# Attention scores formed twice, the second time with the keys on the partitions, and the output weighted by fp32 products

### What is the reference?

```python
g_x = maxpool2x2(conv1x1(x, Wg, bg)).reshape(B, Ci, -1)      # B 4, C 128, Ci 64, 48 x 48 pixels
phi_x = maxpool2x2(conv1x1(x, Wp, bp)).reshape(B, Ci, -1)    # 576 keys
theta_x = conv1x1(x, Wt, bt).reshape(B, Ci, -1)              # 2304 queries
f = jnp.einsum('bcn,bcm->bnm', theta_x, phi_x)
a = jax.nn.softmax(f, axis=-1)
y = jnp.einsum('bnm,bcm->bcn', a, g_x).reshape(B, Ci, H, Wd)
x1 = batchnorm_train(conv1x1(y, Ww, bw), gamma, beta) + x    # mean and variance over all four images
...
# second layer: a 3x3 convolution gives offsets and masks, nine bilinear samples
# for each pixel, a 3x3 convolution of the samples, batch norm with fixed statistics, relu
```

### What was edited?

The row maxima still come from scores with the queries on the partitions, formed now with the high half of theta alone. The negated maxima are turned into a row by three matmuls and copied into row 0 of `theta_lo`, where `phi` has a row of ones. The scores are then formed once more with the keys on the partitions, five blocks of 128 keys and 384 queries, and ScalarE takes the exponential straight from them. The last key block overlaps the one before it, and the weights of the repeated keys are zero. 15 fp32 products per unit, each with 65 columns (g and a column of ones), give y and its denominator with queries on the partitions, and VectorE divides. Three fp32 products per unit collect y's sum and product sum, from which the mean and variance follow by one matmul with W. Only the six units of the own image are turned back and multiplied by W. The diff, cut to its core (long removed stretches, seen in the kernel above, are left out):

```diff
 assert TABLE_ENDS[-1] == TT
 TROWS = PW + TT * CH
 TAPS = CHUNKS * KK
...
+SIDE_PLAN = {}
+for b in range(1, B):
+    for i in range(UPI):
+        SIDE_PLAN[UPI * (b - 1) + i // 2, (1, 3)[i % 2]] = ("phi_g", UPI * b + i)
+        SIDE_PLAN[UPI * (b - 1) + UPI // 2 + i // 2, (1, 3)[i % 2]] = ("theta", UPI * b + i)
+    SIDE_PLAN[UPI * (b - 1) + UPI // 2, 2] = ("turn_g", b)
+for i in range(UPI):
+    SIDE_PLAN[UPI * (B - 1) + i, 1] = ("turn_own", i)
+    SIDE_PLAN[UPI * (B - 1) + i, 3] = ("project_own", i)
+SIDE_PLAN[0, 2] = ("turn_g", 0)
+SIDE_ORDER = [SIDE_PLAN[at] for at in sorted(SIDE_PLAN)]
+ZEROS = 6
+MAX_SLOTS = (0, 2, 3)
+WEIGH_SLOTS = (0, 0, 5, 10, 15)
+SQRT_STEP = 6
+BN0_STEPS = 11
...
+            phi_lo = sb("phi_lo", [CI, M], F32R, scope=att)
+            theta = sb("theta", [C, RING, UN], F32R, scope=att)
+            theta_lo = sb("theta_lo", [C, RING, UN], F32R, scope=att)
+            center = sb("center", [C, 3], scope=att)
+            g_aug = sb("g_aug", [CH, B, NB, CY], scope=att)
+            nmax = sb("nmax", [CH, 2, NCH], F32R, scope=att)
+            e_sb = sb("e_sb", [CH, 2, NB, UN], scope=att)
+            rden = sb("rden", [CH, 2, NCH], scope=att)
+            y_own = sb("y_own", [CH, UPI, NCH, C], scope=att)
+            y_ring = sb("y_ring", [CH, 2, NCH, C], scope=att)
+            y_turned = sb("y_turned", [C, UN], scope=att)
...
+        MAX_BANK, FIRST_MAX_BANK, F_BANK, Y_BANK, GRAM_BANK, ROW_BANK, SIDE_BANK = 0, (0, 2, 4), (2, 3), 4, 5, 6, 7
+        SPREAD_BANK = 4
...
+        def max_bank(n):
+            return FIRST_MAX_BANK[n] if n < NCH else MAX_BANK
+        def f_bank(u, k):
+            return ps[:, F_BANK[(NB * u + k) % 2], 0:UN]
+        def y_tile(u):
+            return y_own[:, u] if u < UPI else y_ring[:, u % 2]
...
+                sp.wait_ge(phi_split, 2 * b + 1)
+                sp.dma_start(phi[CI:C, b, 1].bitcast(F32), phi[0:CI, b, 0].bitcast(F32)).then_inc(phi_ready[b], 16)
                 sp.wait_ge(phi_split, 2 * (b + 1))
-                sp.dma_start(phi[CI:C, b].bitcast(F32), phi[0:CI, b].bitcast(F32)).then_inc(phi_ready[b], 16)
...
+            def turn_g(b):
+                if b:
+                    pe.wait_ge(pg_ready, b + 1)
                 else:
...
+                    pe.wait_ge(g_ready_own, 1)
+                for k in range(NB):
+                    mm = pe.matmul(side(NB * CI)[:, k * CI:(k + 1) * CI], pg[:, b, KEY_AT[k]:KEY_AT[k] + CH],
+                                   ident[:, CI:C], start=True, stop=True)
+                mm.then_inc(g_turned, 1)
...
+            def turn_own(u):
+                pe.wait_ge(yn_ready, u + 1)
+                for t in range(NCH):
+                    tr = pe.transpose(side(UN)[:, t * CH:(t + 1) * CH], y_own[:, u, t, :], ident)
+                tr.then_inc(own_turned, 1)
+            def project_own(u):
+                pe.matmul(side(UN), wwp[:, :], y_turned[:, :], start=True, stop=True).then_inc(wy_done, 1)
...
+            def max_scores(n):
+                u, t = divmod(n, NCH)
+                if n == 0:
+                    pe.wait_ge(theta_ready, UPI)
+                if u % UPI == 0 and t == 0:
+                    pe.wait_ge(phi_ready[u // UPI], 2 * 16)
+                if t == 0:
+                    pe.wait_ge(theta_high, u + 1)
+                if n >= NCH:
+                    pe.wait_ge(nmax_ready, n)
+                for h in range(2):
+                    mm = pe.matmul(ps[:, max_bank(n) + h, 0:MH], theta[:, u % RING, t * CH:(t + 1) * CH],
+                                   phi[:, u // UPI, 0, h * MH:(h + 1) * MH], start=True, stop=True)
+                mm.then_inc(max_done, 1)
+            def turn_maxima(u):
+                pe.wait_ge(nmax_ready, NCH * (u + 1))
+                if u:
+                    pe.wait_ge(row_ready, u)
+                for t in range(NCH):
+                    mm = pe.matmul(ps[:, ROW_BANK, t * CH:(t + 1) * CH],
+                                   nmax[:, u % 2, t:t + 1].to_broadcast([CH, CH]), ident_r[:, :], start=True, stop=True)
+                mm.then_inc(row_turned, 1)
+            def scores(u, k):
+                i, b = NB * u + k, u // UPI
+                if i >= 2:
+                    pe.wait_ge(exp_done, i - 1)
+                pe.matmul(f_bank(u, k), phi[:, b, 0, KEY_AT[k]:KEY_AT[k] + CH], theta[:, u % RING, :],
+                          start=True, stop=False)
                 if k == 0:
...
+                    pe.wait_ge(theta_ready, u + 1)
+                    pe.wait_ge(row_ready, u + 1)
+                pe.matmul(f_bank(u, k), phi[:, b, 1, KEY_AT[k]:KEY_AT[k] + CH], theta_lo[:, u % RING, :],
+                          start=False, stop=True).then_inc(f_done, 1)
...
+            def weigh(u, lo, hi):
                 for i in range(lo, hi):
...
+                    t, k = divmod(i, NB)
+                    if i == 0:
+                        if u:
+                            pe.wait_ge(yn_ready, u)
+                        pe.wait_ge(g_ready, 2 * (u // UPI + 1))
+                    if t == 0:
+                        pe.wait_ge(exp_done, NB * u + k + 1)
+                    mm = pe.matmul(ps[:, Y_BANK, t * CY:(t + 1) * CY], e_sb[:, u % 2, k, t * CH:(t + 1) * CH],
+                                   g_aug[:, u // UPI, k, :], start=(k == 0), stop=(k == NB - 1))
+                if lo < hi == NCH * NB:
                     mm.then_inc(y_done, 1)
+            def gram(u):
+                if u == 0:
+                    pe.wait_ge(pads_set, 4)
+                pe.wait_ge(yn_ready, u + 1)
+                for t in range(NCH):
+                    y = y_tile(u)[:, t, :]
+                    mm = pe.matmul(ps[:, GRAM_BANK, 0:CY], y, y[:, 0:CY], start=(u == 0 and t == 0),
+                                   stop=(u == UNITS - 1 and t == NCH - 1))
+                mm.then_inc(gram_done, 1)
             for u in range(UPI):
                 project_phi_g(u)
             for u in range(UPI):
                 project_theta(u)
...
+            pe.wait_ge(own_weights, 2)
+            pe.transpose(side(C), wwp[:, :], ident).then_inc(wwn_turned, 1)
+            for t in range(NCH):
+                max_scores(t)
+            pe.wait_ge(ident_rounded, 1)
+            turn_maxima(0)
+            pe.wait_ge(zeros_set, ZEROS)
+            pe.wait_ge(nmax_ready, NCH)
+            for s in range(UNITS):
+                for k in range(NB):
+                    if k == NB - 1 and s + 1 < UNITS:
+                        turn_maxima(s + 1)
+                    scores(s, k)
+                    side_job(s, k)
+                    if s + 1 < UNITS and k in MAX_SLOTS:
+                        max_scores(NCH * (s + 1) + MAX_SLOTS.index(k))
+                    if k == 1 and s >= 2:
+                        gram(s - 2)
+                    if k and s:
+                        weigh(s - 1, WEIGH_SLOTS[k - 1], WEIGH_SLOTS[k])
+            weigh(UNITS - 1, 0, NCH * NB)
+            gram(UNITS - 2)
+            gram(UNITS - 1)
+            pe.wait_ge(gram_copied, 1)
+            pe.matmul(ps[:, SPREAD_BANK, 0:CY], wwp[:, :], gram_sb[:, :], start=True, stop=True).then_inc(spread_done, 1)
             def table_group(g):
...
+            def copy_g(b):
+                act.wait_ge(g_turned, b + 1)
+                products = side(NB * CI)
+                act.activation(g_aug[:, b, 0:FULL, 0:CI], products[:, 0:FULL * CI].rearrange("p (k o) -> p k o", o=CI),
+                               ACT.Copy).then_inc(g_ready, 1)
+                act.activation(g_aug[DUP:CH, b, FULL, 0:CI], products[DUP:CH, FULL * CI:NB * CI], ACT.Copy)\
+                    .then_inc(g_ready, 1)
+            def copy_own(u):
+                act.wait_ge(own_turned, u + 1)
+                act.activation(y_turned[:, :], side(UN), ACT.Copy).then_inc(own_copied, 1)
...
+            def copy_row(u):
+                act.wait_ge(row_turned, u + 1)
+                act.activation(theta_lo[0:1, u % RING, :], ps[0:1, ROW_BANK, 0:UN], ACT.Copy).then_inc(row_ready, 1)
+            def exp(u, k):
+                act.wait_ge(f_done, NB * u + k + 1)
+                if u >= 2:
+                    act.wait_ge(y_done, u - 1)
+                act.activation(e_sb[:, u % 2, k, :], f_bank(u, k), ACT.Exp).then_inc(exp_done, 1)
             for u in range(UPI, UPI + UPI // 2):
                 high_x(u)
...
+            for s in range(UNITS):
+                for k in range(NB):
+                    if k == NB - 1 and s + 1 < UNITS:
+                        copy_row(s + 1)
+                    exp(s, k)
+                    copy_beside(s, k)
+                    if s % UPI == UPI // 2 and k == 0 and s // UPI + 1 < B:
+                        phi_high(s // UPI + 1)
+                    if x_unit_at(s, k) is not None:
+                        high_x(x_unit_at(s, k))
             preload(ACT.Sqrt, 1)
-
-
-            act.wait_ge(bn_step, 3)
+            act.wait_ge(gram_done, UNITS)
```

(236 more changed lines are left out.)

176 lines of the change are left out of this document (29 added, 147 removed).

### Where does the old version spend its time?

The page is one execution under the profiler, slowest core; times in us unless marked ns, Lnnn a source line. Parts: engine busy times, 40 slices in busy tenths (PEclk is TensorE's granted clock), DMA queues, the critical chain, the costliest instruction groups (busy, mean ns, idle before and its releaser), DMA issues.

```text
span 355.1 us, 4760 instructions; the slowest of 8 cores (349.1 to 355.1 us)
## 1 busy us (share of the span) xinstructions
PE 256.0 (72%) x1488; PEld 208.3 (59%) x1488; DVE 278.9 (79%) x577; ACT 170.0 (48%) x406; POOL 187.4 (53%) x183
## 2 busy tenths in 40 slices
PE   2979999999999999999999399541134651225654
PEld 0557988999889998899998273230112321122443
DVE  0579999899999999999995755589986676666884
ACT  1368799876898668878885611110010010100112
POOL 4353356432564322334341105888788788877880
PEclk9999999999999999999999699955555585558698
DMA  7375010000100001000000194555645556565561
GB/s 169 133 196 194 2 35 0 1 2 4 33 0 2 0 4 33 2 0 3 1 2 0 28 231 125 166 160 166 185 141 158 161 149 175 153 180 167 146 203 55
DMA packets 14440, 31.63 MB, mean 89 GB/s; under 512 B 1838, under 2 KB 7696, under 8 KB 14416
## 3 DMA queue, kind: packets, MB, share of 16 engines
q0 software_dynamic: 6480, 21.24, 20.7%
q1 hardware_dynamic: 7936, 10.10, 11.0%
HBM read 27.02 MB, written 3.13 MB: 85 GB/s over the span
## 4 chain that ended last, share of the span: by engine, by line
PE 40%; POOL 29%; issue 10%; DVE 8%; DMA 5%; ACT 4%; SPq 2%; POOLq 0%; DVEq 0%; ACTq 0%
POOL patch L1206 29%; PE ps L523 14%; PE ps L464 9%; PE ps L456 9%; SPq L374 2%; DMA x_own<-in_x 2%; PE ps L393 2%; DVE e_lo L946 2%; PE ps L406 2%; DVE nmax L928 1%; DMA patch_table<-stage 1%; PE ps L408 1%; PE ps L407 1%; ACT e_sb L741 1%; PE ps L436 1%
## 5 line engine op out<-in xcount | busy, mean ns | idle before, releaser
L1206 POOL DMA_INDIRECT patch<-patch_table,idx x81 | 106.2, 1312 | 40.0 <-issue 24.4
L1162 POOL TENSOR_SCALAR a_sb<-e_sb,rden 128x640 f32<-128x640 f32 x72 | 58.0, 805 | 93.1 <-DVE rden L936 93.0
L621 PE MATMUL ps<-w,samp 128*128 128x128 f32 x81 | 21.4, 388 | 77.9 <-DVE samp L1129 77.8
L753 ACT ACTIVATE e_hi<-ps 128x256 fp32r<-128x256 f32 (+1 forms) x144 | 60.4, 438 | 24.7 <-PE ps L464 21.2
L1118 DVE TENSOR_TENSOR patch<-patch,wts 128x2048 f32<-128x2048 f32 (+2 forms) x29 | 47.8, 1647 | 29.6 <-DMA patch<-patch_table,idx 29.6
L946 DVE TENSOR_TENSOR e_lo<-ps,e_hi 128x256 fp32r<-128x256 f32 (+1 forms) x144 | 65.8, 483 | 6.4 <-ACT e_hi L753 4.4
L464 PE MATMUL ps<-w,a_sb 128*128 128x128 f32 x360 | 67.3, 273 | 0.5 <-DVE e_lo L946 0.4
L621 PEld LDWEIGHTS ps<-w,samp 128*128 128x128 f32 x81 | 12.5, 188 | 88.4 <-DVE samp L1129 85.9
L823 ACT ACTIVATE cols<-ps 128x512 f32<-128x512 f32 (+2 forms) x29 | 13.6, 469 | 104.1 <-PE ps L621 103.9
L741 ACT ACTIVATE e_sb<-ps,nmax 128x576 f32<-128x576 f32 x72 | 53.2, 739 | 5.6 <-DVE nmax L928 5.4
L456 PE MATMUL ps<-phi,theta 128*128 128x288 f32 x288 | 52.9, 306 | 3.0 <-DMA phi<-phi 1.9
(11 more groups left out here) (98 smaller groups left out, 350.2 us busy)
## 6 DMA issues: line engine op xcount, KB each, us to landing
x_rest<-in_x SPq DMA_DIRECT2D x6, 576.0 KB, 9.6
patch<-patch_table,idx POOLq DMA_INDIRECT x81, 3.7
phi<-phi SPq DMA_DIRECT2D x4, 288.0 KB, 3.0
patch_table<-stage SPq DMA_DIRECT2D x6, 192.0 KB, 5.0
patch_table<-stage SPq DMA_DIRECT2D x4, 256.0 KB, 5.5
x_own<-in_x SPq DMA_DIRECT2D x1, 576.0 KB, 8.2
wd<-in_w_conv SPq DMA_DIRECT2D x1, 576.0 KB, 8.8
x_own<-in_x SPq DMA_DIRECT2D x1, 384.0 KB, 6.9
```

Source lines behind the costliest of these rows:

```text
L621: tr = pe.transpose(ps[:, col_bank(n, i), (k - k0) * CH:(k - k0 + 1) * CH], samp[:, n % NCH, k, :], ident)
L753: act.activation(e_hi[:, u % 2, k0:k1, span], ps[:, turned_bank(n, part), 0:(k1 - k0) * CH].rearrange("p (k n) -> p k n", n=CH), ACT.Copy) ...
L1162: pool.tensor_scalar(a_sb[:, n % 4, :].rearrange("p (h m) -> p h m", h=2), with_twin(e_sb[:, n % 4, :]), rden[:, n % 4:n % 4 + 1], 0.0, AL ...
L1206: pool.indirect_dma_start(patch[:, n % NCH, k].rearrange("p j o -> p (j o)"), None, patches, bass.IndirectOffsetOnAxis(ap=idx[:, n * KK + ...
```

### What were the times without the change?

| What | Value |
| --- | --- |
| time, median of 3 runs | 356.81 us (356.24 to 358.09) |
| the profiled execution | 356.87 us, span of its slowest core 355.1 us |
| TensorE busy | 256.0 us (72%) |
| VectorE busy | 278.9 us (79%) |
| ScalarE busy | 170.0 us (48%) |
| GpSimd busy | 187.4 us (53%) |
| row maxima (L928), VectorE | 72 of 750 ns, 53.8 us |
| exponentials (L741), ScalarE | 72 of 739 ns, 53.2 us |
| low parts (L946), VectorE | 144 of 483 ns, 65.8 us |

### Did it help?

Slower: a run takes 9.7% more time than it did.

The changed kernel takes 391.6 us (median of 4 runs, 390.5 to 403.4) against 356.5 us; the ratio is 1.097, 95% interval 1.093 to 1.101. The forecast was 368 us, range 347 to 386.

A forecast was written before the change was run, and what follows sets the result against it. TensorE was taken to bound the kernel from 20 to 190 us; 25 + 3.5 + 23 x 7.7 + 6.7 put the standard deviation at 212 instead of 196.9 us, 15 later, cut to 11: 368 us, range 347 to 386.

The forecast's parts named there:

- The direction: Whole kernel: slower than before, chance 0.65, against faster 0.29 and same 0.06.
- What follows the batch statistics: Kernel part behind the standard deviation: forecast as unchanged.
- the unit: Three query tiles on TensorE: work of 7.35 us plus 0.35 for gaps, 7.7 us against 7.08 before.
- The turning of g: TensorE work within each group of three query tiles: put at 0.1 us.
- the gaps allowed for: TensorE gaps per three query tiles: 0.35 us, of which 0.2 is the wait for the third row maximum.
- The start: Before the second scores: about 4 us later, after three serial row maxima of 0.75 us, a turn and a copy.
- first step: First three query tiles of the stage, without weighing: short, 3.5 us.
- The end: From the last score to the variance: 6.7 us against 5.8 before.
- The hedge: Standard deviation summed to 15 us later; as shorter products are possible, 11 us was forecast.

### Why was the prediction wrong?

**What held.** TensorE bounds the stage before and after, and that VectorE falls from 18.6 to 9.7 us of 20 and GpSimd from 10 to 2 brings no gain. The direction was forecast, slower, and so was the kind of cause: fp32 products with 65 columns cost far more than their columns. What follows the batch statistics takes as long as before.

**The main cause.** The kernel is slower because TensorE, which sets the pace, got more work per unit. A unit of 384 queries takes 8.19 instead of 6.97 us on average, which is 25.5 of the 35 us. The second scores (ten matmuls, 1.75 us) and the row of maxima (0.34 us), less the half of the first scores that is saved (0.8 us), add 1.3 us of TensorE time. The products that should repay it don't: 15 transposes and 14 rounded matmuls cost 1.65 + 2.45 = 4.1 us, and the 18 fp32 products 36 x 0.112 = 4.0 us, since each is two records and a record costs 0.112 us whether it streams 65 or 128 columns. With rounded products, one record each, the unit took 7.08 us and the kernel 365.3 us; with one of the two second-score terms left out it took 7.36 us and the kernel 374.5 us. Taking back the one gave 26 and the other 17 of the 35 us.

A second part is easily missed. The kernel before gets the output of the 1x1 convolution from its weighing; the changed one turns the own image's result back and multiplies it by W, beside the last six units. Start us, us, line in one of them, core 1 (L457 the turning, L462 the multiplication):

```profile
184.85 0.33 PE ps L457 x3
...
187.93 0.65 PE ps L462 x2
```

That is 0.98 us a unit, 5.9 us in all. With the 1.2 us above it gives the 2.2 us by which each of the last five units got longer (7.87 for 5.65 us, where the kernel before had nothing beside its 5.7 us of scores, transposes and weighing). In the sixteen before them a unit got only 0.90 us longer, since the kernel before also formed W·g there and had gaps; how these two share the 0.3 us was not measured. The price of the own image's part is read from the trace; no run leaves it out.

**The step that was mis-sized: the unit.** The forecast had 7.7 us. It took 0.10 us for a record, from four records with 27 weight columns and 27 streamed ones in 0.62 us; it was 0.106 us plus a stretched matmul behind each ten, 0.112 in all, 0.4 us more over 36 records. A nearer row was at hand: a transpose, one record with 128 weight columns, takes 0.11 us. The turning of the own image's result and its multiplication by W had no term; they are 0.98 us in six units, 0.25 on average. The turning of g was put at 0.1 us; the three steps with it take 9.8 instead of 7.9 us, which is 0.25 on average. Against this, the gaps allowed for, 0.35 us, were near zero. 23 steps of 8.1 instead of 7.7 us are 9 us.

**The start.** The forecast had the first second scores at 25 us and a first step of 3.5 us. They came at 27.5, and the step took 8.3 us. A bias add on VectorE was stretched to 3.96 us by GpSimd's fills beside it, TensorE idled for 5 us and its granted clock fell to 0.50, and the turning of g waited for VectorE and ScalarE. That is 7 us against the forecast. With the fills moved away the kernel gained 4 us. Against the kernel before, whose first unit's result is read at 40.96 us, only 2.5 us are lost.

**The end.** From the end of the last step to the standard deviation it took 10.1 us, not 6.7. The last 15 products wait 0.65 us for the unit before to be divided, and some 2 us behind that wait the granted clock fell from 1.00 to 0.50. Start us, us, line, core 1 of the changed kernel, and then core 6, whose clock stayed at 1.00 until 228 us:

```profile
222.74 4.93 PE ps L534 x30
```

```profile
223.45 3.56 PE ps L534 x30
```

At full clock the 30 records take 3.56 us, on core 1 4.93 us, and the whole way from the last step to the standard deviation is 7.4 us on core 6. So the clock is 2.7 of the 3.4 us. Core 6 had the same wait, so the wait alone doesn't explain the fall. That the clock would fall was nowhere in the forecast, which took full clock for the whole stage.

**The hedge.** The terms summed to a standard deviation 15 us late, and the forecast was cut to 11 because shorter products seemed possible. No row of the trace showed a record shorter than 0.10 us, and every miss (2.5 at the start, 4.8 in the first step, 9.2 in the units, 3.4 at the end) went the same way. So the time fell 6 us outside the range.

### What carries over to other kernels?

Price a matmul that streams 128 columns or fewer by its records and its weight columns: an fp32 product with 128 weight columns cost 0.22 us whether it streamed 65 or 128 columns, and a rounded one with 66 half of that. Beyond that the streamed columns do count: rounded matmuls with the same weight columns took 0.13 us for 288 columns and 0.175 for 384. A change that relieves other engines is worth nothing while TensorE stays fully busy; add up its instructions first, those behind a burst and the side work of every unit included. A wait on TensorE can cost more than its length, as the work behind it may run at half clock: behind a wait of 0.65 us, 30 records took 4.93 us on one core and 3.56 at full clock on another.

### What was not expected of the hardware?

- With 64 weight columns in place of 128 a record still cost 0.092 us instead of 0.112: 0.073 us within the burst, and a longer matmul behind it.
- A bias add of 64 x 576 elements took 3.96 us beside GpSimd's fills and 1.12 us without them.
- With the maxima left out, the granted clock fell to 0.50 behind a wait of about 1 us and then stayed there for over 100 us on one core, though TensorE was busy for 20 of 20 us; cores of one execution took between 346.0 and 398.3 us.
